# Reordered opening and moved sums in an adaptive-norm transformer block in split fp32

## The chip, the cores and the metric

One core of a Trainium2 chip runs the whole program. The metric is device microseconds of one launch, the median of several runs. The engines are named as in the profile: PE is TensorE (PEld its weight loads), DVE is VectorE, ACT is ScalarE, POOL is GpSimd, SP is the queue that issues most DMAs.

## The reference

S = 2048 tokens of width 256. Six vectors `sa, ca, ga, sb, cb, gb` come from `silu(c) @ wmod`. Cut to what matters:

```
h = layernorm(x) * (1 + ca) + sa
q, k, v = split(rms(h) @ w_qkv.T);  q = rms(q);  k = rms(k)
w = exp(k)
y = sigmoid(q) * cumsum(w * v) / (cumsum(w) + 1e-6)
u, g = split(y @ w_swiglu.T)
x = x + ga' * (h + (u * silu(g)) @ w_out.T)
h = layernorm(x) * (1 + cb) + sb
x = x + gb' * (h + (silu(h @ w_gate.T) * (h @ w_up.T)) @ w_down.T)
```

`ga'` and `gb'` are the gates with their magnitude kept at 0.25 or more. The two cumulative sums run over all tokens; all arithmetic is fp32.

## The kernel before, in words

The tokens are cut into four chunks of 512. Each matrix operand is split into a high part, rounded to fp32r, and a low part, the rest, and each product is made of three: high by high, low weight by high, high weight by low. ScalarE rounds the high parts, VectorE (for activations) and GpSimd (for weights) subtract to get the low parts.

After an opening come eight blocks of eight hidden tiles: block 0 is the mixer (MIX) of chunk 0, then follow MIX 1, FFN 0, MIX 2, FFN 1, MIX 3, FFN 2, FFN 3. The loop on every engine goes over t = 8b + j. For a tile TensorE makes the gate and the up product (12 products of 512 columns, L444 to L449), ScalarE takes silu (L677), VectorE multiplies (`mul_tile`, L976), ScalarE rounds (`hi_tile`, L683), VectorE subtracts (`lo_tile`, L981), and TensorE makes the down product of the tile two places back (12 products of 256 columns, L466 to L468). Gate and up banks are two each, so tile t's up product waits for `lo_tile(t - 2)`. At a block's start the two output banks are taken out by VectorE (`take_out`, L954) and the first down product waits for that (L461).

In these tiles the work of later chunks is placed by hand, with conditions on b and j, in one order for each engine, tied by semaphores. In blocks 1 and 3 (`PROJECT_IN`) chunk 2 and 3 are projected: h is transposed at j = 4, k is projected at j = 5 and q at j = 6; `sum_of_squares` (L890 to L892) adds the two feature tiles of the squares in a bank and splits the sum. TensorE may write q's second tile into that bank only when k's split sum has been taken from it. In blocks 0, 2 and 4 (`SCAN_IN`) the rms factors come from logarithm and exponential (table load at L767, back at L778), then `norm` (L882), `sum_weights` (a scan, L905, and a copy of its last column), `denominator` (L922), `recip_guess` (L614, L616), `den_by_guess` (L929), `numerator` (a scan, L912), GpSimd's `guess_times_num` (L1203), `finish_y` (L936) and `y_low` (L942). The denominator's reciprocal g is a guess d^-1 with one Newton step: y = (d g - 2) (num g) with the sign of num turned.

The opening (DMA queue L278 to L296; TensorE L473 to L504; ScalarE L685 to L739; VectorE L983 to L1052; GpSimd L1205 to L1234) does for chunk 0 the modulation products, layer norm, rms, transposes, projections, sums and y, and for chunk 1 h and the k and q projections. `keep_warm` is filler: products whose result nobody reads. fp32 products (ones, modulation, transposes) are two instructions each.

Of the kernel before, what the change touches and what calls it, by code (L numbers as in the profile page):

```python
# [74 lines left out]
WARM = 7  # L75
# [8 lines left out]
def adaln_kernel(nc, x_d, c_d, wmod_d, wqkv_d, wmix_up_d, wmix_out_d, wffn_up_d, wffn_down_d, out_d):  # L84
# [3 lines left out]
    with ctx:  # L88
# [186 lines left out]
        @block.sync  # L275
        def _(sp):

            sp.dma_start(c_sb[:, :], c_d).then_inc(c_in, 16)  # L278
            tok_v = x_d.rearrange("a (c t p) d -> p (a c) t d", p=P, t=TT)
            sp.dma_start(tok[:, 0, 0:2], tok_v[:, 0, 0:2]).then_inc(tok_first_in[0], 16)  # L280
            for part in range(3):
                sp.dma_start(wqkv_raw[:, part], wqkv_d[:, part]).then_inc(wqkv_in[part], 16)
                if part == 0:
                    sp.dma_start(wmod[:, 2], wmod_d[:, 2]).then_inc(wmod_in[2], 16)
                    sp.dma_start(wmod[:, 3:6], wmod_d[:, 3:6]).then_inc(wmod_in[3], 16)
            sp.dma_start(tok[:, 1], tok_v[:, 1]).then_inc(tok_in[1], 16)
            sp.dma_start(up_raw[MIX][:, 0:2], wmix_up_d[:, 0:2]).then_inc(up_first_in, 16)
            sp.dma_start(down_raw[MIX][:, 0:2], wmix_out_d[:, 0:2]).then_inc(down_first_in, 16)
            sp.dma_start(up_raw[MIX][:, 2:J], wmix_up_d[:, 2:J]).then_inc(up_rest_in, 16)
            sp.dma_start(down_raw[MIX][:, 2:J], wmix_out_d[:, 2:J]).then_inc(down_rest_in, 16)  # L290
            half = J // 2
            for n in range(2):
                sp.dma_start(up_raw[FFN][:, n * half:(n + 1) * half], wffn_up_d[:, n * half:(n + 1) * half]).then_inc(ffn_in, 16)
            sp.dma_start(down_raw[FFN][:, :, :], wffn_down_d).then_inc(ffn_in, 16)
            for c in range(2, NC):
                sp.dma_start(tok[:, c], tok_v[:, c]).then_inc(tok_in[c], 16)  # L296

            out_v = out_d.rearrange("a (c t p) d -> p (a c) t d", p=P, t=TT)
            for c in range(NC):
                for f in range(2):  # L300
                    sp.wait_ge(out_taken, 2 * BLOCKS.index((FFN, c)) + f + 1)
                    sp.dma_start(out_v[:, c, 2 * f:2 * f + 2], tok[:, c, 2 * f:2 * f + 2]).then_inc(stored, 16)
            sp.wait_ge(stored, 16 * 2 * NC)

        @block.tensor
        def _(pe):
            def modulation(m, part, bank, plus_one=False):

                pe.wait_ge(wmod_in[part], 16)
                if plus_one:  # L310
                    for half in range(2):
                        nc.tensor.matmul(bank[:, half * P:(half + 1) * P], ones[0:1, :], ones[0:1, :], start=half == 0, stop=False, skip_group_check=True)
                for k in range(KD):
                    last = nc.tensor.matmul(bank[:, 0:D], silu_c_wide[:, k, :], wmod[:, m, k, :], start=k == 0 and not plus_one,
                                            stop=k == KD - 1, skip_group_check=plus_one)
                last.then_inc(mod_ps_ok, 1)
# [158 lines left out]
            pe.wait_ge(wide_ok, KD)  # L475
# [57 lines left out]
        def _(act):  # L533
# [202 lines left out]
            for j in (3, 4, 5):  # L736
                split_up_hi(MIX, j)
# [3 lines left out]
            for t in range(NB * J + 1):  # L741
# [7 lines left out]
                if b == 0:  # L749
# [6 lines left out]
                    if j == 1:  # L756
                        split_down_hi(MIX, 4)
                        for n in (6, 7):
                            split_up_hi(MIX, n)
# [43 lines left out]
        def _(dve):  # L803
# [127 lines left out]
            def finish_y(c, f):  # L931

                settle()
                dve.wait_ge(ng_ok, KD * c + f + 1)
                bank = y_bank(c, f)[:, :]
                nc.vector.scalar_tensor_tensor(out=bank, in0=bank, scalar=-2.0, in1=v_fm[:, f, :],  # L936
                                               op0=ALU.add, op1=ALU.mult).then_inc(y_ok, 1)
# [76 lines left out]
            for t in range(TT // 2):  # L1014
                later(nc.vector.bn_stats(stats[:, t, :], tok[:, 1, t, :]))
            take_h(0)
            for t in range(TT // 2, TT):
# [25 lines left out]
            den_by_guess(0, 1)  # L1043
            numerator(0, 1)
            for f in range(KD):
                finish_y(0, f)
# [6 lines left out]
            for t in range(NB * J + 1):  # L1053
                b, j = divmod(t, J)
                if b >= 1 and j == 2 and b not in SCAN_IN:
                    take_out(b - 1)
                if t >= 1 and not split_early(t - 1):
# [19 lines left out]
                if b in SCAN_IN:  # L1077
                    c = SCAN_IN[b]
                    if j == (2 if b == 0 else 0):
                        norm("k", c, 0)  # L1080
                        norm("k", c, 1)
                        norm("q", c, 0)
                        if b == 0:
                            lo_tile(t)
                        sum_weights(c, 0)
                        norm("q", c, 1)
# [16 lines left out]
                    if j == (5 if b == 0 else 4):  # L1103
                        finish_y(c, 0)
                        finish_y(c, 1)
                        y_low(c, 0)
# [3 lines left out]
                if j == 1 and b - 1 in SCAN_IN and b >= 2:  # L1110
# [3 lines left out]
                if b in PROJECT_IN:  # L1114
# [6 lines left out]
                    if j == 6:  # L1121
                        sum_of_squares("k", PROJECT_IN[b])
# [11 lines left out]
        def _(pool):  # L1134
# [63 lines left out]
            def guess_times_num(c):  # L1198

                for f in range(KD):  # L1200
# [19 lines left out]
            pool.wait_ge(num_ok, 1)  # L1220
            split_up_lo(nc.gpsimd, pool.wait_ge, MIX, 2)
            guess_times_num(0)
# [9 lines left out]
            pool.wait_ge(v_used, 2 * KD)  # L1232
            for j in range(5, J):
                split_down_lo(nc.gpsimd, pool.wait_ge, MIX, j)  # L1234
            guess_times_num(1)
# [58 lines left out]
```

## Time and profile before

| | |
|---|---|
| median of 3 runs | 344.9 us (342.57, 344.90, 344.95) |
| profiled execution, its own time | 343.66 us |
| its span | 341.9 us |
| PE busy | 333.8 us, 98% |
| DVE, ACT, POOL busy | 211.9, 171.5, 107.8 us |
| ACT busy from 40 to 50 us | 9.94 us |
| DMA in the first four slices of 8.5 us | 251, 410, 417, 184 GB/s |

The profiled execution is one of several; what is worked out from its rows belongs to its 343.66 us, of which 1.8 us lie outside the span. The share of busy time says how little room TensorE has; an engine with a lower share can still decide when TensorE goes on.

### The profile page before, as it was taken

Reading aid. Unit: us, or ns where it says so; the run is one execution under the profiler, and the core shown is the slowest. Engines: PE = TensorE matmul, PEld = TensorE weight load, DVE = VectorE, ACT = ScalarE, POOL = GpSimd, SP = SyncE. Lnnn points to the kernel's source line nnn. Section 1 sums busy time; section 2 is a strip of 40 time slices with the busy share of each in tenths; the row PEclk is TensorE's granted clock in tenths of the full one; section 3 lists DMA queues with packets and bytes.
Section 4 is the critical chain, followed back from the end, with each engine's and each line's share of the span. In section 5 each row is a group of like instructions: output and inputs, shape, how many; then the busy total and the mean of one; then the engine's idle time right before and its main releaser. Section 6 shows DMA issues by size and latency. Waiting matters only on the chain.

```text
span 341.9 us, 4938 instructions
## 1 busy us (share of the span) xinstructions
PE 333.8 (98%) x1858; PEld 287.4 (84%) x1858; DVE 211.9 (62%) x394; ACT 171.5 (50%) x328; POOL 107.8 (32%) x105
## 2 busy tenths in 40 slices
PE   7998999999999999999999999999999999999996
PEld 6965878888898887888888887888888888888885
DVE  3699899965557478985652558993633364254333
ACT  4688998465475586333533477242522233342330
POOL 1575790595889940215350000310000000000000
PEclk9999999999999999999999999999999999999999
DMA  7995000000000000000100000000100000001001
GB/s 251 410 417 184 0 0 2 0 3 0 3 0 1 2 0 2 0 0 2 61 1 2 1 2 0 0 2 0 63 0 0 2 1 0 2 1 63 0 0 63
DMA packets 6488, 13.17 MB, mean 39 GB/s; under 512 B 576, under 2 KB 4672, under 8 KB 5952
## 3 DMA queue, kind: packets, MB, share of 16 engines
q1 hardware_dynamic: 5904, 12.06, 9.4%
q10 hardware_dynamic: 560, 0.79, 0.7%
q8 instruction: 15, 0.25, 0.3%
q14 instruction: 9, 0.07, 0.1%
HBM read 10.75 MB, written 2.10 MB: 38 GB/s over the span
## 4 chain that ended last, share of the span: by engine, by line
PE 65%; DVE 11%; ACT 10%; issue 6%; POOL 2%; DVEq 0%; POOLq 0%; ACTq 0%
PE out_ps L466 7%; PE out_ps L468 7%; PE out_ps L467 7%; PE up_ps L444 7%; PE gate_ps L445 7%; PE gate_ps L444 7%; PE gate_ps L449 7%; PE up_ps L449 7%; PE up_ps L445 7%; DVE k_sum L905 2%; PE tr_ps L339 2%; ACT hid_hi L683 1%; ACT silu L677 1%; POOL v_fm L1203 1%; ACT L767 1%
## 5 line engine op out<-in xcount | busy, mean ns | idle before, releaser
L976 DVE TENSOR_TENSOR up_ps<-up_ps,silu 128x512 f32<-128x512 f32 x64 | 44.5, 696 | 67.8 <-PE up_ps L449 66.7
L683 ACT ACTIVATE hid_hi<-up_ps 128x512 fp32r<-128x512 f32 x64 | 38.3, 599 | 61.6 <-DVE up_ps L976 61.6
L677 ACT ACTIVATE silu<-gate_ps 128x512 f32<-128x512 f32 x64 | 38.4, 600 | 56.3 <-PE gate_ps L449 56.3
L981 DVE TENSOR_TENSOR hid_lo<-up_ps,hid_hi 128x512 fp32r<-128x512 f32 x64 | 43.7, 684 | 24.5 <-ACT hid_hi L683 24.5
L466 PE MATMUL out_ps<-mix_down_hi,hid_hi 128*128 128x256 f32 x128 | 36.4, 284 | 0.3 <-DVE tok L954 0.3
L468 PE MATMUL out_ps<-ffn_down_hi,hid_lo 128*128 128x256 f32 x128 | 36.2, 283 | 0.0
L467 PE MATMUL out_ps<-ffn_down_lo,hid_hi 128*128 128x256 f32 x128 | 36.2, 283 | 0.0
L468 PE MATMUL out_ps<-mix_down_hi,hid_lo 128*128 128x256 f32 x128 | 36.2, 283 | 0.0
L467 PE MATMUL out_ps<-mix_down_lo,hid_hi 128*128 128x256 f32 x128 | 36.2, 283 | 0.0
L466 PE MATMUL out_ps<-ffn_down_hi,hid_hi 128*128 128x256 f32 x128 | 36.1, 282 | 0.0
L1203 POOL TENSOR_TENSOR v_fm<-v_fm,k_sum 128x512 f32<-128x512 f32 x8 | 11.2, 1394 | 61.5 <-DVE carry L914 59.2
L444 PE MATMUL up_ps<-x_hi,ffn_up_hi 128*128 128x512 f32 x64 | 25.5, 398 | 0.5 <-DVE hid_lo L981 0.5
L466 PEld LDWEIGHTS out_ps<-mix_down_hi,hid_hi 128*128 128x128 f32 x128 | 24.4, 191 | 1.8 <-issue 0.7
L466 PEld LDWEIGHTS out_ps<-ffn_down_hi,hid_hi 128*128 128x128 f32 x128 | 24.4, 191 | 1.2
L467 PEld LDWEIGHTS out_ps<-ffn_down_lo,hid_hi 128*128 128x128 f32 x128 | 24.4, 191 | 1.2
L467 PEld LDWEIGHTS out_ps<-mix_down_lo,hid_hi 128*128 128x128 f32 x128 | 24.4, 191 | 1.1
L444 PE MATMUL gate_ps<-y_hi,mix_up_hi 128*128 128x512 f32 x64 | 25.3, 396 | 0.0
L445 PE MATMUL gate_ps<-x_hi,ffn_up_lo 128*128 128x512 f32 x64 | 25.3, 395 | 0.0
L445 PE MATMUL gate_ps<-y_hi,mix_up_lo 128*128 128x512 f32 x64 | 25.2, 394 | 0.0
L444 PE MATMUL up_ps<-y_hi,mix_up_hi 128*128 128x512 f32 x64 | 25.1, 393 | 0.1
L444 PE MATMUL gate_ps<-x_hi,ffn_up_hi 128*128 128x512 f32 x64 | 25.2, 394 | 0.0
L445 PE MATMUL up_ps<-x_hi,ffn_up_lo 128*128 128x512 f32 x64 | 24.9, 390 | 0.0
(208 smaller groups left out, 780.6 us busy)
## 6 DMA issues: line engine op xcount, KB each, us to landing
ffn_up_raw<-wffn_up SPq DMA_DIRECT2D x2, 1024.0 KB, 16.6
out<-tok SPq DMA_DIRECT2D x8, 256.0 KB, 2.3
tok<-x SPq DMA_DIRECT2D x3, 512.0 KB, 20.6
mix_up_raw<-wmix_up SPq DMA_DIRECT2D x1, 1536.0 KB, 11.7
ffn_down_raw<-wffn_down SPq DMA_DIRECT2D x1, 1024.0 KB, 19.6
wqkv_raw<-wqkv SPq DMA_DIRECT2D x3, 256.0 KB, 7.6
wmod<-wmod SPq DMA_DIRECT2D x1, 768.0 KB, 7.4
mix_down_raw<-wmix_out SPq DMA_DIRECT2D x1, 768.0 KB, 12.8
```

The source lines that it names most:

```text
L339: last = nc.tensor.transpose(tr_ps[f][:, t * P:(t + 1) * P], src[:, t, f * P:(f + 1) * P], ident[:, :])
L444: nc.tensor.matmul(bank[:, :], hi[:, j, k, which, :], src_hi[:, k, :], start=k == 0, stop=False)
L445: nc.tensor.matmul(bank[:, :], lo[:, j, k, which, :], src_hi[:, k, :], start=False, stop=False)
L449: last = nc.tensor.matmul(bank[:, :], hi[:, j, k, which, :], src_lo[:, k, :], start=False, stop=k == KD - 1)
L466: nc.tensor.matmul(bank[:, cols_t], hid_hi[:, s, rows], hi, start=j == 0 and tt % 2 == 0, stop=False, skip_group_check=True)
L467: nc.tensor.matmul(bank[:, cols_t], hid_hi[:, s, rows], lo, start=False, stop=False, skip_group_check=True)
L468: last = nc.tensor.matmul(bank[:, cols_t], hid_lo[:, s, rows], hi, start=False, stop=j == J - 1, skip_group_check=True)
L677: nc.scalar.activation(silu[:, t % 2, :], gate_ps[t % 2][:, :], ACT.Silu).then_inc(silu_ok, 1)
L683: nc.scalar.activation(hid_hi[:, t % HS_SLOTS, :], up_ps[t % 2][:, :], ACT.Copy).then_inc(hid_hi_ok, 1)
L976: nc.vector.tensor_tensor(up_ps[t % 2][:, :], up_ps[t % 2][:, :], silu[:, t % 2, :], ALU.mult).then_inc(hid_ok, 1)
L981: nc.vector.tensor_tensor(hid_lo[:, s, :], up_ps[t % 2][:, :], hid_hi[:, s, :].bitcast(f32), ALU.subtract).then_inc(hid_lo_ok, 1)
L1203: nc.gpsimd.tensor_tensor(v_fm[:, f, :], v_fm[:, f, :], k_sum_of(c, f), ALU.mult).then_inc(ng_ok, 1)
```

## The change

It changes the order of work and a few waits. One arithmetic step of chunk 0 is regrouped: for feature tile 1, the factor (d g - 2) is multiplied by g on VectorE, and then by the numerator, where before GpSimd multiplied the numerator by g. The later counts of `ng_ok` go down by one accordingly.

```diff
-WARM = 7
+WARM = 8
   SP queue: c, x[0] first half, then
-    wqkv[0], wmod[2], wmod[3:6], wqkv[1], wqkv[2], x[1]
+    wqkv[0], wmod[2], wmod[3:6], x[1], wqkv[1], wqkv[2]
   TensorE, modulation:
-    pe.wait_ge(wmod_in[part], 16)
     if plus_one: (two one-row products into the bank)
+    pe.wait_ge(wmod_in[part], 16)
     for k in range(KD):
+        pe.wait_ge(wide_ok, k + 1)
-pe.wait_ge(wide_ok, KD)             (ahead of the first modulation)
   ScalarE, ahead of y_high(0) and in block 0, j == 1:
-    for j in (3, 4, 5): split_up_hi(MIX, j)     ...  for n in (6, 7):
+    for j in (3, 4): split_up_hi(MIX, j)        ...  for n in (5, 6, 7):
   VectorE, opening:
-    bn_stats of 2 of chunk 1's tiles, take_h(0), the other 2
+    bn_stats of 3 of chunk 1's tiles, take_h(0), the last
     den_by_guess(0, 0); den_by_guess(0, 1)
+    settle()
+    bank = y_bank(0, 1)[:, :]
+    later(nc.vector.scalar_tensor_tensor(out=bank, in0=bank, scalar=-2.0, in1=k_sum_of(0, 1), op0=ALU.add, op1=ALU.mult))
     numerator(0, 1)
-    for f in range(KD): finish_y(0, f)
+    finish_y(0, 0)
+    dve.wait_ge(num_ok, KD)
+    nc.vector.tensor_tensor(bank, bank, v_fm[:, 1, :], ALU.mult).then_inc(y_ok, 1)
   VectorE, blocks:
+    if b in PROJECT_IN and j == 6: sum_of_squares("k", ...)   (ahead of lo_tile(t - 1); was behind mul_tile(t))
     norm("q", c, 0)
+    norm("q", c, 1)
     ...
     sum_weights(c, 0)
-    norm("q", c, 1)
     denominator(c, 0)
     if j == (5 if b == 0 else 4): finish_y(c, 0); finish_y(c, 1)
+    if j == (6 if b == 0 else 4):
         y_low(c, 0); y_low(c, 1)
-    if j == 1 and b - 1 in SCAN_IN and b >= 2: take_x(...)
+    if j == 2 and b - 1 in SCAN_IN and b >= 2: take_x(...)
   GpSimd:
     scale_by_rms(1)
-    pool.wait_ge(num_ok, 1)
+    pool.wait_ge(den_ok, KD)
     split_up_lo(MIX, 2)
-    guess_times_num(0)
+    guess_times_num(0, (0,))
+    pool.wait_ge(y_ok, KD)
     split_up_lo(MIX, 3)
     ...
-    pool.wait_ge(v_used, 2 * KD)
+    guess_times_num(1)
     for j in range(5, J): split_down_lo(MIX, j)
-    guess_times_num(1)
     modulate(2)
```

## Rows read from the trace of the kernel before

**Rows 1.** Waits of PE, 39 to 342 us: us in total, times, longest.

```profile
PE up_ps L444 <- DVE hid_lo L981: 0.5, 2, 0.3
...
PE tr_ps L425 <- DVE ss_lo L892: 0.3, 1, 0.3
```

**Rows 2.** Timeline of PE, 0 to 12 us: start, us, what, [idle before].

```profile
1.45 3.36 PE L330 MATMUL out_ps<-ones 128*128 128x128 f32 x14 [1.45 <-DVE minus_half L990]
5.34 1.19 PE L312 MATMUL gate_ps<-ones 1*128 1x128 f32 x4 [0.53 <-DMA wmod<-wmod]
6.45 3.54 PE L314 MATMUL gate_ps<-wmod,silu_c_wide 128*128 128x256 f32 x8
9.83 1.03 PE L314 MATMUL out_ps<-wmod,silu_c_wide 128*128 128x256 f32 x4
```

**Rows 3.** The DMAs of wqkv by tile (issue times), and by issue (us to landing).

```profile
L282 SPq DMA_DIRECT2D wqkv_raw<-wqkv x3: 459/497/543, 1.6 to 3.6; - x3
...
wqkv_raw<-wqkv SPq DMA_DIRECT2D x3, 256.0 KB, 7.6
```

**Rows 4.** Timeline, 25 to 48 us, and L922 by source (ns, min/median/max).

```profile
29.97 1.28 POOL L251 TENSOR_TENSOR mix_up_lo<-mix_up_raw,mix_up_hi 128x512 fp32r<-128x512 f32 x1
...
30.75 1.66 DVE L922 SCALAR_TENSOR_TENSOR gate_ps<-q_fm,k_sum 128x512 f32<-128x512 f32 x2
...
33.05 1.10 PE L370 MATMUL tr_ps<-h_lo,wqkv_hi 128*128 128x512 f32 x2
...
38.09 1.72 PE L330 MATMUL up_ps<-ident 128*128 128x128 f32 x14
...
38.24 0.70 DVE L936 SCALAR_TENSOR_TENSOR gate_ps<-gate_ps,v_fm 128x512 f32<-128x512 f32 x1 [0.85 <-POOL v_fm L1203]
38.85 1.45 DVE L942 TENSOR_TENSOR y_lo<-gate_ps,y_hi 128x512 fp32r<-128x512 f32 x2
...
39.63 0.47 PE L444 MATMUL gate_ps<-y_hi,mix_up_hi 128*128 128x512 f32 x1
...
L922 DVE SCALAR_TENSOR_TENSOR gate_ps<-q_fm,k_sum x2: 685/870/1055, 30.7 to 31.7; 128x512 f32<-128x512 f32 x2
```

**Rows 5.** Timeline of ACT, DVE and POOL, 43 to 82 us.

```profile
45.72 1.22 ACT L663 ACTIVATE mix_up_hi<-mix_up_raw 128x512 fp32r<-128x512 f32 x2
...
50.53 1.28 DVE L882 TENSOR_TENSOR k_fm<-k_fm,tr_ps 128x512 f32<-128x512 f32 x2 [0.61 <-ACT tr_ps L580]
...
60.35 2.96 POOL L255 TENSOR_TENSOR mix_down_lo<-mix_down_raw,mix_down_hi 128x256 fp32r<-128x256 f32 x3 [8.30 <-DVE v_fm L899]
...
61.66 1.06 DVE L929 TENSOR_TENSOR tr_ps<-q_fm,k_sum 128x512 f32<-128x512 f32 x1
...
70.63 0.59 ACT L683 ACTIVATE hid_hi<-up_ps 128x512 fp32r<-128x512 f32 x1
```

**Rows 6.** Timeline of PE around 63 and 72 us (tiles 5 and 7).

```profile
63.36 0.50 PE L444 MATMUL up_ps<-y_hi,mix_up_hi 128*128 128x512 f32 x1
...
72.12 0.50 PE L444 MATMUL up_ps<-y_hi,mix_up_hi 128*128 128x512 f32 x1
```

**Rows 7.** Timeline of POOL and DVE, 79 to 104 us.

```profile
79.71 1.04 POOL L1146 TENSOR_TENSOR h_rms<-h_rms,minus_half 128x4 f32<-128x4 f32 x1
...
82.85 1.13 DVE L855 TENSOR_SCALAR hs_tok<-x_tok,h_rms 128x256 f32<-128x256 f32 x4
```

**Rows 8.** Timeline of DVE and PE around 110 us (block 1).

```profile
109.68 0.69 DVE L892 TENSOR_TENSOR ss_lo<-tr_ps,ss_hi 128x512 fp32r<-128x512 f32 x1
...
110.43 0.50 PE L365 MATMUL tr_ps<-h_hi,wqkv_hi 128*128 128x512 f32 x1
```

**Rows 9.** Timeline of DVE and PE in block 2.

```profile
124.04 1.28 DVE L905 TENSOR_TENSOR_SCAN k_sum<-one_col,carry,k_fm 128x512 f32<-128x512 f32 x1 [0.33 <-ACT k_fm L601]
...
134.26 0.50 PE L444 MATMUL up_ps<-x_hi,ffn_up_hi 128*128 128x512 f32 x1 [0.25 <-DVE hid_lo L981]
```

**Rows 10.** Timeline of PE in block 3.

```profile
166.37 0.36 PE L466 MATMUL out_ps<-mix_down_hi,hid_hi 128*128 128x256 f32 x1 [0.32 <-DVE tok L954]
```

More of the change, by code:

```diff
@@ L280, in _ @@
             sp.dma_start(tok[:, 0, 0:2], tok_v[:, 0, 0:2]).then_inc(tok_first_in[0], 16)
-            for part in range(3):
+            sp.dma_start(wqkv_raw[:, 0], wqkv_d[:, 0]).then_inc(wqkv_in[0], 16)
+            sp.dma_start(wmod[:, 2], wmod_d[:, 2]).then_inc(wmod_in[2], 16)
+            sp.dma_start(wmod[:, 3:6], wmod_d[:, 3:6]).then_inc(wmod_in[3], 16)
+            sp.dma_start(tok[:, 1], tok_v[:, 1]).then_inc(tok_in[1], 16)
+            for part in (1, 2):
                 sp.dma_start(wqkv_raw[:, part], wqkv_d[:, part]).then_inc(wqkv_in[part], 16)
[L283 to L286, printed above, removed]
             sp.dma_start(up_raw[MIX][:, 0:2], wmix_up_d[:, 0:2]).then_inc(up_first_in, 16)
@@ L474, in _ @@
             keep_warm(out_ps[0], WARM)
-            pe.wait_ge(wide_ok, KD)
             modulation(1, 0, gate_ps[1], plus_one=True)
@@ L735, in _ @@
                 split_down_hi(MIX, j)
-            for j in (3, 4, 5):
+            for j in (3, 4):
                 split_up_hi(MIX, j)
@@ L757, in _ @@
                         split_down_hi(MIX, 4)
-                        for n in (6, 7):
+                        for n in (5, 6, 7):
                             split_up_hi(MIX, n)
@@ L933, in finish_y @@
                 settle()
-                dve.wait_ge(ng_ok, KD * c + f + 1)
+                dve.wait_ge(ng_ok, KD * c + f + (1 if c == 0 else 0))
                 bank = y_bank(c, f)[:, :]
@@ L1013, in _ @@
             dve.wait_ge(tok_in[1], 16)
-            for t in range(TT // 2):
+            for t in range(TT - 1):
                 later(nc.vector.bn_stats(stats[:, t, :], tok[:, 1, t, :]))
             take_h(0)
-            for t in range(TT // 2, TT):
+            for t in range(TT - 1, TT):
                 later(nc.vector.bn_stats(stats[:, t, :], tok[:, 1, t, :]))
@@ L1043, in _ @@
             den_by_guess(0, 1)
+            settle()
+            bank = y_bank(0, 1)[:, :]
+            later(nc.vector.scalar_tensor_tensor(out=bank, in0=bank, scalar=-2.0, in1=k_sum_of(0, 1), op0=ALU.add, op1=ALU.mult))
             numerator(0, 1)
-            for f in range(KD):
-                finish_y(0, f)
+            finish_y(0, 0)
+            dve.wait_ge(num_ok, KD)
+            nc.vector.tensor_tensor(bank, bank, v_fm[:, 1, :], ALU.mult).then_inc(y_ok, 1)
             for f in range(KD):
@@ L1056, in _ @@
                     take_out(b - 1)
+                if b in PROJECT_IN and j == 6:
+                    sum_of_squares("k", PROJECT_IN[b])
                 if t >= 1 and not split_early(t - 1):
@@ L1109, in _ @@
                     ln1_stats(PROJECT_IN[b + 1])
-                if j == 1 and b - 1 in SCAN_IN and b >= 2:
+                if j == 2 and b - 1 in SCAN_IN and b >= 2:
                     take_x(BLOCKS[b - 2][1])
@@ L1121, in _ @@
                     if j == 6:
-                        sum_of_squares("k", PROJECT_IN[b])
                         sum_of_squares("q", PROJECT_IN[b])
@@ L1196, in gate_of, with guess_times_num @@
                 link(nc.gpsimd.tensor_tensor(gate, gate, sign, ALU.mult))
-            def guess_times_num(c):
-                for f in range(KD):
+            def guess_times_num(c, tiles=range(KD)):
+                for f in tiles:
                     pool.wait_ge(num_ok, KD * c + f + 1)
```

## The prediction, made before the changed kernel was run

> **What bounds the kernel now.** I read the views in this order: the busy table of the page, the waits of TensorE, the timeline of the opening, then the timelines of the blocks where TensorE stands. The busy table (above) gives TensorE 333.8 of 341.9 us, so only what stops or delays TensorE counts. After the first hidden tile, at 39.63 us, the view of waits charges it with 0.5 us for VectorE's low part of the hidden and 0.3 for the split sum of squares [rows 1], beside one wait of 0.3 for the take-out of a bank [rows 10]. The reader is to see that this is an understatement. In the timeline products of 512 columns last 0.39 us, overlap, and follow each other every 0.227; a stand is what lies between two starts beyond that, and the first product behind it lasts 0.50 instead of 0.39 and costs 0.11 more [rows 6, 8]. So read, tile 5 loses 0.22 us at 63.36 and tile 7 loses 0.37 at 72.12; block 1 loses 0.37 at 110.43, block 2 about 0.52 at 134.26, block 3 0.55 at 166.37 [rows 6, 8 to 10]. Blocks 3 and 4 repeat the patterns of 110.43 and 134.26, as the program is the same there. Ahead of 39.63 us TensorE partly runs filler (10 and 14 keep-warm products), so there the chain of h, then that of y, decides.
>
> **Opening, up to the normalised h.** Seven keep-warm calls are 14 products in 3.36 us; TensorE then stands 0.53 us for the modulation weights, and only then runs the four one-row products that wait for nothing [rows 2]. Their pitch is 0.214 us (3.36 less the tail of the last, over 14). With eight calls the filler ends at 5.03 instead of 4.60; the one-row products follow at once, and the first modulation product starts at about 6.02 instead of 6.45: 0.43 earlier. The waits moved behind are met by then (the weights' landing released the row at 5.34). The wait for the wide copy of silu(c) now comes per half; nothing stands there, price 0. But the eight modulation products take 3.54 us and the next four 1.03 [rows 2]: 0.43 us each at first and 0.22 from about 9.6 us on, so the clock rises from its lower level (1.2 GHz) to 2.4 GHz there. If it rises at the same instant, 0.43 us of the stream moved from the slow to the fast side is worth half, 0.22 us. TensorE is busy without a gap from there to the transposes of h, so these, and all of the opening behind them, come 0.22 earlier. Bounds: 0 and 0.43; value 0.22.
> The page of the Trainium skill "TensorE: Matmul & The Clock Gate" (Part 1) says the array starts throttled, sustained activity releases it, and the point differs from run to run. The row agrees that it starts slow. By that rule the filled 0.53 us could bring the rise forward; that is a rival below.
>
> **DMA order.** Tokens of chunk 1 go ahead of the q and v weights, past two transfers of 256 KB, and delay them by their own 512 KB. The three weight parts are issued from 1.6 to 3.6 us and land 7.6 us later [rows 3]; with the token issue (0.5 to 1 us, estimated from the issues of these rows) and its bytes ahead (about 1.3 us at the 410 GB/s in the table) they land near 13. They are first read after h's high part is taken, past 16 us. Price 0, some 3 us of cover. Three instead of two statistics run before VectorE's take of h: one more 0.37 us inside a wait, price 0, and the gain behind it also meets a wait for ScalarE.
>
> **Chunk 0's low weight split.** In the trace GpSimd splits tile 2 at 29.97 (1.28 us) while VectorE forms the two denominators from 30.75 [rows 4]. Of these the shortest took 685 ns and the other 1055 [rows 4]: 0.37 lost. Moving the split behind both denominators gives it back: the low parts of h come 0.37 earlier, the second product from them no longer stands (two products in 1.10 us, not 0.62 [rows 4]), and TensorE reaches its last filler 0.4 earlier, at 37.7. What is late next is y, which is bound by ScalarE's logarithm and exponential and gains nothing here.
> "SBUF — State Buffer" of the Trainium skill ("Who interferes with whom") says a VectorE instruction with two SBUF inputs waits for a GpSimd one that started first. The trace agrees (1055 against 685 ns).
>
> **Last product of chunk 0.** Before: scan, finish tile 0, wait for GpSimd's product of v and the guess, finish tile 1 at 38.24 to 38.94, y's low part at 38.85 (two in 1.45), first hidden product at 39.63, just when the filler of 1.72 us from 38.09 ends [rows 4]. After: VectorE does one operation more (0.70 us [rows 4]) ahead of the scan, then scan, finish tile 0, and a plain product, with no wait for GpSimd (0.85 in this chain). By steps: the guess products end at 35.4, the added one at 36.1, scan and carry at 37.5, tile 0 at 38.1 to 38.2, tile 1 at 38.8. So y's last tile is 0.15 earlier, but its first some 0.75 later, which ScalarE's shorter queue (two weight splits instead of three) just fits. y's low part starts at 38.8 and the first hidden tile at 39.50: 0.13 gained (bounds -0.3 if the pipelined operations settle slowly, and 0.3). With the 0.22, hidden tile 0 starts at about 39.3.
>
> **Block 0.** (a) The weight split taken off ScalarE before y goes ahead of tile 1's high part. Splits cost 0.52 in a row (two in 1.22 [rows 5]), and ScalarE is full from there to the two rms factors (9.94 of the 10 us from 40 to 50, in the table), for which VectorE waits 0.61 before it normalises k at 50.53 [rows 5]. So that chain is 0.51 later; less the 0.13 it inherits, 0.38. (b) The second norm of q now stands ahead of the scan: same work, but it had filled the settling time between copy and denominator (scan, 0.15 copy, then start), so 0.17 more. Together the second denominator is 0.55 later, and the table load, silu and product of tile 3 with it. (c) GpSimd's three late splits (2.96 us from 60.35) move behind the guess products; the product at 61.66 that took 1.06 beside them [rows 5] takes 0.69: 0.2 back, as the high part is then late next. The low part of tile 3 is thus 0.35 to 0.4 later, so tile 5's stand grows by about 0.38. (d) y's low parts move behind tile 6's product. That frees 1.2 us of VectorE before the low part of tile 5, but its high part is only made at 70.63 to 71.23, behind ScalarE's take of y [rows 5]; so the gain is 0.15. Tile 7 starts at 72.35 instead of 72.12 [rows 6], before the common 0.22. Block 0 thus eats what the opening brought: net 0 by tile 7 (bounds -0.5 and +0.5). y's low part is ready near 74, asked for near 76.
> GpSimd's moved splits (2.2 to 3 us) now delay h of chunk 2. Its rms was ready at 80.75, VectorE took it at 82.85 [rows 7]: cover 2.1 us, and VectorE has 1 us more before TensorE asks for the emptied bank (about 86.1: 72.12 plus three rounds of 4.2 us and the rest of the round). Price 0, cover 3.1 us in all.
>
> **Blocks 1 and 3, sum of squares of k.** It ended at 109.68 + 0.69 and TensorE's second q product started at 110.43 [rows 8]: that is the stand. Now it goes ahead of the low part and the product of tile 14, which had VectorE wait for TensorE; its input is ready at about 105.9, its path of 2.1 us (three operations of 0.69 and their settling) ends near 108.1. Tile 13's low part moves from 106.5 to 108, tile 14's product from 107.6 to 108.7; they are asked for past 111. The stand goes: 0.37 us each, 0.74 (bounds 0.4 and 0.8).
> **Blocks 2 and 4, norm of q.** VectorE stands 0.33 before the scan at 124.04 [rows 9]. The norm (0.60) fills it, the scan starts 0.21 later, and the denominator, relieved of the norm, 0.20 earlier. Tile 19's stand at 134.26 shrinks by 0.20 in total: 0.40 for two blocks (bounds 0 and 0.6).
> **Block 3, low part of x.** It stands ahead of the take-out of the banks, for which TensorE stands 0.32 at 166.37 [rows 10], 0.55 with the first product's extra. Behind tile 26's product it delays nobody; take-out ends 1 us before it is asked for. 0.55 (bounds 0.3 and 0.6). Block 5 has the same move and no stand: 0.
>
> **Sum.** -0.35 opening, +0.36 block 0, -0.37, -0.20, -0.92, -0.20 for blocks 1 to 4: -1.7 us. The profiled execution took 343.66 us (span 341.9), so 342.0. It lies 1.2 us under the median of 344.9, and the three runs spread over 2.4; the sum is made against the profiled one.
>
> **Rivals.** (1) The clock rises earlier because TensorE no longer stands at 4.8. For it: the slow stretch reaches 8 us into constant work after that gap; against: the gap was short. If it rises before the modulation, eight products at 0.22 instead of 0.43 save up to 1.7, held back by landings; the transposes come about 1.3 earlier instead of 0.22: 340.9. It would also explain the spread of the runs. (2) The stands are passed on: one engine's order is as full as before, and TensorE waits for the next item (tile 14's product, the high part, silu). For it: block 0 above, and VectorE full there; against: in blocks 1 and 3 it had idle time. Only a fifth of the gain remains: 343.3. (3) Slower: GpSimd's late splits. If they and the products behind them cost more than the 3.1 us of cover, every further us stands in TensorE at the first down product of block 1. At 4.8 us late the gain is gone, at 6 the time is 344.9, at 7 slower. For it: GpSimd operations near VectorE scans stretch; against: 2.2 to 3 us is the work moved, and GpSimd had 0.4 idle there.
>
> **Chances.** Forecast 0.52, earlier clock 0.25, passed on 0.17, slower 0.06. The range 340.4 to 343.5 holds the forecast with its bounds, most of (1) and (2). 1% is about what a measurement of this kernel can tell; against the median of 344.9 the border is 341.5. Below it lie (1) and a fifth of the forecast: faster 0.33, same 0.63, slower 0.04.
>
> **What would show it.** First modulation product near 6.0 and no gap before it; first denominator at 0.69 us; first hidden product at 39.2 to 39.4; tile 5's stand grown to about 0.6; no stand at q's second product in blocks 1 and 3, none at the first down product of block 3; a smaller one at tile 19. Wrong it would be if the opening moved by over 0.7 us (clock), or if tile 7 came over 0.5 late or early.

## The result, and the profile after

The changed kernel took 342.43 us (median of 14 runs, 340.80 to 343.06), the kernel before, on the same chip, 343.99 (14 runs, 341.85 to 345.56). The ratio is 0.9946, interval 0.9929 to 0.9963: 0.54% faster. The forecast of -1.7 us against the 343.66 of the profiled execution is a ratio of 0.9951. The absolute time came 0.4 higher than the 342.0 given: 0.3 of it is that the execution profiled of before lay that much under the median of its kernel over 14 runs, and 0.1 is missing gain (1.56 between the medians). PE is busy for 332.9 of 341.2 us (333.8 of 341.9 before); the profiled execution took 343.01 us, the upper end of its runs.

The opening comes first. The timeline of TensorE in the changed kernel, which answers to [rows 2] (its line numbers are one higher, for the one-row products one lower):

```profile
1.45 3.79 PE L331 MATMUL out_ps<-ones 128*128 128x128 f32 x16 [1.45 <-DVE minus_half L990]
5.17 0.71 PE L311 MATMUL gate_ps<-ones 1*128 1x128 f32 x4
5.80 1.13 PE L315 MATMUL gate_ps<-wmod,silu_c_wide 128*128 128x256 f32 x4
8.15 1.72 PE L315 MATMUL gate_ps<-wmod,silu_c_wide 128*128 128x256 f32 x4 [1.22 <-DMA wmod<-wmod]
9.67 1.91 PE L315 MATMUL out_ps<-wmod,silu_c_wide 128*128 128x256 f32 x4
...
16.10 1.04 PE L340 MATMUL tr_ps<-ident,hs_tok 128*128 128x128 f32 x8
```

The row of the page with the clock, in tenths of full speed by slices of 8.5 us (before, all forty digits are 9; the row has no record ahead of the first rise and shows full speed there, so the slow stretch up to it is read from the durations of products, 0.43 us each instead of 0.22):

```profile
PEclk9799999999999999999999999999999999999999
```

The stand before the one-row products is gone, and four modulation products take 1.13 us: the engine is at 2.4 GHz, where before it was at 1.2. It then runs out of weights and stands 1.22 us, and the next four take 1.72: the clock has fallen. By the trace's clock record it rose at 5.14, fell at 8.55 and rose again at 11.96, against one rise at 9.62 before. The transposes of h start at 16.10, before at 15.13. So in this execution the opening lost 0.97 us, and the blocks behind it had to earn that back.

Chunk 0's last products, the timeline from 31 us [rows 4]:

```profile
31.69 1.30 DVE L922 SCALAR_TENSOR_TENSOR gate_ps<-q_fm,k_sum 128x512 f32<-128x512 f32 x2
33.08 1.30 POOL L251 TENSOR_TENSOR mix_up_lo<-mix_up_raw,mix_up_hi 128x512 fp32r<-128x512 f32 x1 [2.14 <-DVE gate_ps L922]
...
36.29 0.70 DVE L1046 SCALAR_TENSOR_TENSOR gate_ps<-gate_ps,k_sum 128x512 f32<-128x512 f32 x1
...
36.90 1.27 DVE L912 TENSOR_TENSOR_SCAN v_fm<-one_col,carry,v_fm 128x512 f32<-128x512 f32 x1
...
38.73 1.72 PE L331 MATMUL up_ps<-ident 128*128 128x128 f32 x14
38.90 0.69 DVE L1050 TENSOR_TENSOR gate_ps<-gate_ps,v_fm 128x512 f32<-128x512 f32 x1
39.02 1.20 ACT L623 ACTIVATE y_hi<-gate_ps 128x512 fp32r<-128x512 f32 x2 [0.42 <-DVE gate_ps L936]
39.65 1.29 DVE L942 TENSOR_TENSOR y_lo<-gate_ps,y_hi 128x512 fp32r<-128x512 f32 x2
...
40.45 0.47 PE L445 MATMUL gate_ps<-y_hi,mix_up_hi 128*128 128x512 f32 x1
```

The two denominators last 1.30 us together (1.66 before), no row waits for GpSimd's product, and the first hidden product comes 24.35 us after the transposes of h (40.45 less 16.10; before 39.63 less 15.13 = 24.50).

The waits of TensorE from 39 us on [rows 1], one row in block 0, and its rows at the five places where it stood before (tiles 5, 7 and 19, q's second product, block 3's first down product) [rows 6, 8 to 10]:

```profile
PE up_ps L445 <- DVE hid_lo L981: 0.8, 3, 0.4
PE tr_ps L426 <- DVE ss_lo L892: 0.3, 1, 0.3
```

```profile
49.58 0.50 PE L426 MATMUL tr_ps<-ss_hi,ones_r 128*128 128x512 f32 x1 [0.27 <-DVE ss_lo L892]
...
63.84 0.39 PE L450 MATMUL gate_ps<-y_lo,mix_up_hi 128*128 128x512 f32 x1
64.63 0.50 PE L445 MATMUL up_ps<-y_hi,mix_up_hi 128*128 128x512 f32 x1 [0.40 <-DVE hid_lo L981]
...
73.27 0.50 PE L445 MATMUL up_ps<-y_hi,mix_up_hi 128*128 128x512 f32 x1
...
110.87 0.62 PE L371 MATMUL tr_ps<-h_lo,wqkv_hi 128*128 128x512 f32 x2
111.33 0.39 PE L366 MATMUL tr_ps<-h_hi,wqkv_hi 128*128 128x512 f32 x1
...
134.78 0.50 PE L445 MATMUL up_ps<-x_hi,ffn_up_hi 128*128 128x512 f32 x1 [0.17 <-DVE hid_lo L981]
...
166.18 0.39 PE L450 MATMUL up_ps<-y_lo,mix_up_hi 128*128 128x512 f32 x1
166.41 0.28 PE L467 MATMUL out_ps<-mix_down_hi,hid_hi 128*128 128x256 f32 x1
```

Read as in the prediction (start less the start before, less 0.227, plus 0.11 where the first product lasts 0.50): tile 5 now stands 0.67 us (64.63 - 63.84 - 0.23 = 0.56, and 0.11), before 0.22; tile 7 0.26, before 0.37; tile 19 0.43, before 0.52. q's second product and block 3's first down product follow their predecessors without a gap. The take-out's wait is no longer in the list. The wait of 0.3 for the split sum of squares still is, as it was never the stand in question: it lies in block 0, at 49.58 here and at 48.77 before, 0.27 both times, and the change doesn't touch it. Of the stand at q's second product in block 1 the list of before has nothing.

From the starts of the first hidden products of the blocks, the whole difference of the two profiled executions (us):

| stretch | before | after | difference | forecast |
|---|---|---|---|---|
| start to transposes of h | 15.13 | 16.10 | +0.97 | -0.22 |
| transposes to hidden tile 0 | 24.50 | 24.35 | -0.15 | -0.13 |
| tile 0 to tile 7's up product | 32.48 | 32.82 | +0.34 | +0.36 |
| from there to the end of block 1 | 44.93 | 44.51 | -0.42 | -0.37 |
| block 2 | 36.86 | 36.66 | -0.20 | -0.20 |
| block 3 | 42.52 | 41.56 | -0.96 | -0.92 |
| block 4 | 36.88 | 36.66 | -0.22 | -0.20 |
| tiles 40 to 63 | 98.00 | 98.01 | 0 | 0 |

All behind the transposes sums to -1.61 (forecast -1.46); all with the opening to -0.64. The medians differ by 1.56.

### The profile page after: what moved, and what is told of

It is laid out like the page before. It is cut to its first block, busy times and chain, and to the rows that moved or that the text cites. A ratio compares the mean times of both kernels' runs of the same rounds, so it can differ in the third digit from the quotient of the medians.

```text
span 341.2 us, 4943 instructions
## 1 busy us (share of the span) xinstructions
PE 332.9 (98%) x1860; PEld 287.9 (84%) x1860; DVE 211.2 (62%) x395; ACT 171.6 (50%) x328; POOL 106.3 (31%) x104
## 4 chain that ended last, share of the span: by engine, by line
PE 76%; ACT 10%; DVE 8%; DMA 2%; issue 2%; POOL 1%; ACTq 0%; DVEq 0%
PE out_ps L469 8%; PE out_ps L468 8%; PE out_ps L467 8%; PE up_ps L445 7%; PE gate_ps L446 7%; PE up_ps L446 7%; PE up_ps L450 7%; PE gate_ps L445 7%; PE gate_ps L450 7%; DVE k_sum L905 2%; DMA wmod<-wmod 2%; PE tr_ps L340 2%; DVE q_fm L922 1%; ACT silu L677 1%; DVE k_fm L882 1%
## 5 line engine op out<-in xcount | busy, mean ns | idle before, releaser
L1209 POOL TENSOR_TENSOR v_fm<-v_fm,k_sum 128x512 f32<-128x512 f32 x7 | 9.8, 1407 | 66.1 <-DVE carry L914 66.0
L467 PEld LDWEIGHTS out_ps<-ffn_down_hi,hid_hi 128*128 128x128 f32 x128 | 24.4, 191 | 1.2
L468 PEld LDWEIGHTS out_ps<-ffn_down_lo,hid_hi 128*128 128x128 f32 x128 | 24.4, 191 | 1.2
L467 PEld LDWEIGHTS out_ps<-mix_down_hi,hid_hi 128*128 128x128 f32 x128 | 24.4, 191 | 1.1
L468 PEld LDWEIGHTS out_ps<-mix_down_lo,hid_hi 128*128 128x128 f32 x128 | 24.4, 191 | 1.1
```

The costliest lines, as they stand in the source:

```text
L467: nc.tensor.matmul(bank[:, cols_t], hid_hi[:, s, rows], hi, start=j == 0 and tt % 2 == 0, stop=False, skip_group_check=True)
L468: nc.tensor.matmul(bank[:, cols_t], hid_hi[:, s, rows], lo, start=False, stop=False, skip_group_check=True)
L1209: nc.gpsimd.tensor_tensor(v_fm[:, f, :], v_fm[:, f, :], k_sum_of(c, f), ALU.mult).then_inc(ng_ok, 1)
```

## The experiments

All were timed beside the kernel before on the same chip as they; for the two with a single run no ratio is given. "T to 0" is transposes of h to hidden tile 0, "0 to 7" is hidden tile 0 to tile 7's up product. All diffs are against the changed kernel unless they say otherwise.

| kernel | ratio to before | interval | transposes | T to 0 | 0 to 7 | tile 5 | clock up at |
|---|---|---|---|---|---|---|---|
| before | 1 | | 15.13 | 24.50 | 32.48 | 0.22 | 9.62 |
| changed | 0.9946 | 0.9929, 0.9963 | 16.10 | 24.35 | 32.82 | 0.67 | 5.14, down 8.55, 11.96 |
| VectorE's blocks only | 0.9949 | 0.9922, 0.9977 | 15.69 | 24.50 | 32.57 | 0.42 | 10.79 |
| split back | 0.9917 | 0.9880, 0.9954 | 15.76 | 24.36 | 32.33 | 0.16 | 4.70, down 8.12, 11.53 |
| norm back (one run) | | | 15.78 | 24.38 | 32.78 | 0.62 | 4.60, down 8.02, 11.43 |
| opening only | 0.9981 | 0.9963, 0.9999 | 14.96 | 24.37 | 32.22 | 0 | 9.42 |
| splits behind exp | 0.9983 | 0.9958, 1.0007 | 15.23 | 24.38 | 34.46 | 2.2 | 9.96 |
| split back, weight first | 0.9902 | 0.9873, 0.9932 | 15.47 | 24.38 | 32.30 | 0.15 | 10.45 |
| the same, norm back | 0.9878 | 0.9853, 0.9904 | 13.18 | 24.38 | 32.12 | 0 | 5.71 |
| seven filler calls | 0.9942 | 0.9919, 0.9965 | 15.78 | 24.39 | 32.82 | | 4.84, down 8.26, 11.67 |
| before, weight first | 0.9989 | 0.9960, 1.0019 | 15.02 | 24.51 | 32.50 | | 9.45 |
| early low split (one run) | | | 15.92 | 24.43 | 32.85 | | 4.59, down 8.01, 11.42 |

**VectorE's blocks only.** The opening, ScalarE's and GpSimd's order as before; of the change only the moves in VectorE's blocks:

```diff
 as in the kernel before: WARM, SP's order, modulation, chunk 0's products, ScalarE's and GpSimd's order
 as changed: sum_of_squares("k"), norm("q", c, 1), y_low, take_x in VectorE's blocks
```

> The kernel before with only the four moves on VectorE in the blocks (sum of squares of k, norm of q, y's low part, low part of x); opening, ScalarE and GpSimd as before. If the stands are what these moves take away (my theory), TensorE's start of tile 63 less that of tile 0 falls by 1.5 us: 0.37 to 0.4 each in blocks 1 and 3, 0.2 each in blocks 2 and 4, 0.55 in block 3, and block 0 stays within 0.2. The opening stays as before, 24.5 us from the transposes of h to tile 0. Ratio to the kernel before 0.995 to 0.996. If the stands are passed on to the next item (rival), less than 0.8 us of the 1.5 comes.

342.23 us (10 runs) against 344.11 (28): -1.9, by the ratio -1.75. From tile 0 on it is 1.73 faster: +0.09, -0.43, -0.20, -0.96, -0.23. So these moves are nearly all of the gain, and the stands weren't passed on. Tile 5's stand is 0.42 instead of 0.22; of the four moves the norm is the one that lies ahead of it.

**Split back.**

```diff
-for j in (3, 4): split_up_hi(MIX, j)        ...  for n in (5, 6, 7):
+for j in (3, 4, 5): split_up_hi(MIX, j)     ...  for n in (6, 7):
```

> The changed kernel with ScalarE's split of up-weight tile 5 back ahead of y's high part. Theory: this split delays the rms factors by 0.4 to 0.5 us and makes tile 5's stand grow from 0.2 to 0.67; with it back the stand is 0.2 to 0.3, and since ScalarE waited 0.42 us for y there, tile 0 starts no later against the transposes (at most 0.1). Tile 7 is 0.35 to 0.45 us earlier against the transposes than in the changed kernel; ratio to before 0.993. Rival: the added 0.17 of the norm of q and VectorE's order hold tile 3's low part, then the stand stays above 0.5 and nothing is gained.

341.62 us (7 runs). Tile 5's row:

```profile
63.31 0.62 PE L450 MATMUL gate_ps<-y_lo,mix_up_hi 128*128 128x512 f32 x2
63.81 0.50 PE L445 MATMUL up_ps<-y_hi,mix_up_hi 128*128 128x512 f32 x1
```

The stand is 0.16 instead of 0.67, block 0 shorter by 0.49, and transposes to tile 0 stay at 24.36. So the move of the split cost 0.5 us and bought nothing in the traces: y's high parts don't need it.

**Norm back.** In block 0 alone, q's second norm behind the scan again.

```diff
-norm("q", c, 1)
+if b > 0: norm("q", c, 1)
 sum_weights(c, 0)
+if b == 0: norm("q", c, 1)
```

> The changed kernel with the second norm of q back in its old place in block 0 alone. Theory: the second denominator of chunk 1 and with it silu and low part of tile 3 come 0.15 to 0.2 us earlier against tile 0; tile 5's stand falls from 0.67 to about 0.5, tile 8 starts 0.15 to 0.2 earlier against tile 0 (35.6 instead of 35.75). Rival: the stand is set by ScalarE's order alone, and it stays at 0.67.

342.69 us in one run. Tile 5 stands 0.62, only 0.05 less than with the norm in its new place, and not the 0.5 expected. The scan moved earlier, beside a GpSimd split (0.75 us from 53.52), and lasted longer than the 1.27 of the others; that this ate the rest is argued from the one row.

```profile
53.94 1.42 DVE L905 TENSOR_TENSOR_SCAN k_sum<-one_col,carry,k_fm 128x512 f32<-128x512 f32 x1
```

**Opening only.** Opening, DMA order and GpSimd's order as changed; VectorE's blocks and ScalarE's splits as before.

```diff
 as changed: WARM, SP's order, modulation, chunk 0's products, GpSimd's order
 as in the kernel before: sum_of_squares, norm, y_low, take_x, ScalarE's splits
```

> The changed kernel with its opening (eight keep-warm calls, waits, DMA order, chunk 0's last product, GpSimd's order) and without the moves in the blocks, ScalarE's split among them. Theory: transposes to tile 0 take 24.35 us, 0.15 less than before, the blocks as before; the start of the transposes hangs on when the clock rises and on the landing of the second modulation weight, so the single time can lie 1 us to either side; over the runs the opening is worth 0.1 to 0.6 us, ratio 0.998 to 1.0. Rival: the filled gap makes the clock rise earlier for good, then the ratio is 0.996 or lower and transposes start near 14 us.

343.36 us (10 runs) against 344.11, by the ratio -0.65. Its profiled execution has the late rise, and so shows what the filled gap is worth without a change of clock:

```profile
5.16 1.22 PE L311 MATMUL gate_ps<-ones 1*128 1x128 f32 x4
6.31 3.51 PE L315 MATMUL gate_ps<-wmod,silu_c_wide 128*128 128x256 f32 x8
9.66 1.03 PE L315 MATMUL out_ps<-wmod,silu_c_wide 128*128 128x256 f32 x4
```

The first modulation product starts 0.14 earlier than before, not 0.43. In block 0 GpSimd's splits behind the guess products give back 0.26 (32.48 to 32.22), forecast 0.2.

**Splits behind exp.** ScalarE's last splits go behind the rms factors, so that VectorE needn't wait for these.

```diff
-for n in (5, 6, 7): split_up_hi(MIX, n)    (j == 1)
+for n in (6, 7): split_up_hi(MIX, n)       (j == 2, behind the exponential; tile 5 ahead of y again)
```

> The changed kernel with ScalarE's split of up-weight tile 5 ahead of y, and those of tiles 6 and 7 only behind the exponentials of q in block 0. Theory: the rms factors of chunk 1 then wait for TensorE's sums and not for ScalarE, 1 us earlier, and the stands of tiles 5 and 7 (0.67 and 0.26 us) go: tile 8 starts 0.7 to 0.9 us earlier against the transposes than in the changed kernel, ratio to before 0.992. Rival (contention): GpSimd's low splits then run beside VectorE's scans and denominators, which have two inputs in SBUF; each that meets one lasts 0.3 to 1 us longer, and less than half of the gain comes, with durations of 1.0 us and more at the denominators.

343.74 us (10 runs; one of 347.61 is left out of the ratio). The theory fell and the rival, contention, held. The split weights come later, GpSimd's low splits with them, and these now run while VectorE makes the second denominator and scales the tokens of chunk 2:

```profile
55.64 2.29 POOL L251 TENSOR_TENSOR mix_up_lo<-mix_up_raw,mix_up_hi 128x512 fp32r<-128x512 f32 x1 [6.75 <-ACT mix_up_hi L663]
...
57.14 1.34 DVE L922 SCALAR_TENSOR_TENSOR q_fm<-q_fm,k_sum 128x512 f32<-128x512 f32 x1
58.41 3.20 DVE L848 TENSOR_SCALAR x_tok<-tok,mean_var,rstd 128x256 f32<-128x256 f32 x4
...
65.42 0.50 PE L445 MATMUL up_ps<-y_hi,mix_up_hi 128*128 128x512 f32 x1 [1.92 <-DVE hid_lo L981]
```

In the changed kernel these two last 0.69 and 1.38 us. The stretch grows by 2.5 us in one chain and ends as a stand at tile 5; block 0 is 1.6 longer. "SBUF — State Buffer" of the Trainium skill ("Who interferes with whom") says that a tensor_scalar in a two-port mode, too, takes the pair that VectorE shares with GpSimd, and that the one that issued first holds it. The rows agree: the scaling has one tensor input, and 1.38 us became 3.20; GpSimd's own split took 2.29 instead of about 1.3. Which mode the scaling ran in no row shows.

**Split back, weight first.** The second modulation's weight, for which TensorE stood 1.22 us, goes third on SP's queue instead of third on ScalarE's.

```diff
-sp: wqkv[0], wmod[2], wmod[3:6], x[1] ...   act: wmod[1], wmod[0]
+sp: wmod[0], wmod[2], wqkv[0], wmod[3:6], x[1] ...   act: wmod[1]
 ScalarE: tile 5's split back ahead of y
```

> The kernel with ScalarE's split back ahead of y, and the second modulation weight (256 KB) loaded third on SyncE's queue, ahead of the k weights and the third modulation weight, instead of third on ScalarE's queue. Theory: when the clock rises before the modulation, TensorE runs ahead of this weight, stands 1.1 to 1.2 us, and the clock falls again for 3.4 us, so the early rise is lost; with the weight there by 7 us the stand is at most 0.3 us, the clock stays up, and the transposes of h start near 14 us; with a late rise nothing changes against the run that had one (14.96). Median 0.3 to 0.8 us below the kernel with the split alone, ratio to before 0.988 to 0.991. Rival: the rise and fall have nothing to do with that stand (the clock falls again without it), or all transfers share the engines and the weight lands no earlier; then the ratio stays 0.991 to 0.993 and a stand above 0.8 us is seen again after an early rise.

341.54 us (6 runs: 339.74, 339.91, and four from 341.50 to 341.96) against 344.45. The profiled execution is one of the upper four and has one late rise, at 10.45. The ratio lies in the range of the theory, but its interval (0.9873 to 0.9932) holds the rival's too, and the median is that of the split alone (341.62, on another chip): that the weight order pays by itself is not shown.

**The same, norm back.** The edit of before, and in block 0 the norm behind the scan.

> As the kernel with the second modulation weight first, and in block 0 alone the second norm of q back between the copy and the denominator. Theory: moved ahead of the scan it costs 0.15 to 0.2 us there, as the settling between copy and denominator is no longer filled; back in place, silu of tile 3 comes 0.15 to 0.2 earlier against tile 0, which TensorE no longer waits for, since tile 5's stand is already gone; the only place it can show is tile 7's stand (0.26 with its ramp), which falls to 0.1 or less. From tile 0 to tile 8: 35.26 less 0.1 to 0.2. Ratio as for the other within 0.001. Rival: the norm in its new place spares VectorE a wait and costs nothing; then silu of tile 3 moves by less than 0.05.

339.64 us (6 runs: four from 339.49 to 339.64, 340.76, 341.48) against 344.45: 1.2% faster than before, and its interval lies below that of the change. Its opening:

```profile
5.16 0.96 PE L312 MATMUL gate_ps<-ones 1*128 1x128 f32 x4
6.05 1.99 PE L316 MATMUL gate_ps<-wmod,silu_c_wide 128*128 128x256 f32 x8
7.88 1.03 PE L316 MATMUL out_ps<-wmod,silu_c_wide 128*128 128x256 f32 x4
...
13.18 1.04 PE L341 MATMUL tr_ps<-ident,hs_tok 128*128 128x128 f32 x8
```

Eight products in 1.99 us without a gap, the clock stays at 2.4 GHz from 5.71 on, and the transposes start at 13.18, 2.3 before those of the kernel above (15.47). The norm is worth the other 0.18 (0 to 7: 32.12, not 32.30): the second denominator comes 17.40 after tile 0 instead of 17.58, and tile 5 no longer stands. The other 1.7 us between the medians of these two kernels isn't the norm: four of six executions lie in the lower group here, two of six there. This is the one profiled execution in which the clock rose early and stayed up. Its rise, at 5.71, is also later than the 4.6 to 5.1 of those that fell, so one execution doesn't separate the missing stand from the later rise.

**Seven filler calls.**

```diff
-WARM = 8
+WARM = 7
```

> The changed kernel with seven keep-warm calls instead of eight. Theory: without the eighth call the one-row products start 0.43 earlier and TensorE then stands for the first modulation weight, which lands near 5.2; the first modulation product starts at 5.5 to 5.9 instead of 6.3 at the slow clock, worth 0.2 us or nothing, ratio 0.993 to 0.996. Rival (filled gap): the eighth call is what lets the clock rise early; without it the executions with an early rise vanish and the median is 0.5 us or more above the changed kernel's, ratio 0.996 to 0.998.

342.36 us (7 runs), the time of the changed kernel. In its profiled execution the clock rises early with seven calls too, and the same stand follows:

```profile
5.41 1.13 PE L315 MATMUL gate_ps<-wmod,silu_c_wide 128*128 128x256 f32 x4
7.84 1.70 PE L315 MATMUL gate_ps<-wmod,silu_c_wide 128*128 128x256 f32 x4 [1.30 <-DMA wmod<-wmod]
```

So the early rise doesn't need the eighth call, and no gain by that call is seen.

**Before, weight first.** The kernel before with the DMA order of the weight alone:

```diff
 (against the kernel before)
-sp: wqkv[0], wmod[2], wmod[3:6], wqkv[1] ...   act: wmod[1], wmod[0]
+sp: wmod[0], wmod[2], wqkv[0], wmod[3:6], wqkv[1] ...   act: wmod[1]
```

> The kernel before, with one edit: the weights of the second modulation (of the scale) are taken from ScalarE's queue and put third on SyncE's, ahead of the projection weights, with the third part behind them. Theory: the early weight is worth something only where TensorE is fast early. With seven filler calls and the stand of 0.53 us at 4.8 us, the kernel before may also see its clock rise at 5 us in some executions; then the weight that lands at about 7 instead of 7.8 keeps it up and saves near 2 us, as in the changed kernel. If that happens in a part of the executions only, the ratio is 0.995 to 0.999, and the times fall in two groups about 1.5 to 2 us apart. Rival: without the stand filled the clock never rises before 9 us, TensorE comes to the second weight late anyway, and the time is that of the kernel before: ratio 0.999 to 1.001, second modulation at 8.2 to 8.3 us, transposes of h at 15.1 to 15.7.

343.52 us (10 runs) against 343.82 (13). The interval holds both 1 and the theory's 0.995, so the time decides nothing. The clock does tell something. An execution in which it falls back for 3.4 us shows a mean of 0.993 to 0.995 over its span (3.4 us at half speed in 341 is 0.005; up to 0.002 more comes from a last microsecond at the lower clock): so it is in all five profiled executions with the fall, and in none of the others, which show 0.998 to 1.000. By this mark:

| kernels | executions with the fall | their median | the others' median |
|---|---|---|---|
| before, in these experiments | 11 of 55 | 344.61 | 344.01 |
| changed | 3 of 14 | 343.01 | 342.11 |
| the seven other kernels without the weight first | 13 of 46 | | |
| weight first (three kernels) | 0 of 22 | | |

So the kernel before has early rises and falls too, about as often as the changed one, and with the weight first there was none, where the share of all the others (27 of 115) would have given about five. That a held early rise pays in the kernel before is not shown: its profiled execution had the late rise.

The mark shows a fall, not an early rise that holds. For that there is an estimate. Behind the transposes the profiled executions of all kernels hardly differ but by what was changed (98.0 us for tiles 40 to 63, 24.35 to 24.51 to tile 0), so the difference between two executions of one kernel is put down to the opening. The kernel before has executions down to 341.85, 1.8 us under the profiled one, which puts the transposes near 13.3; "split back" has 339.53, 2.7 under, near 13.0. That is the 13.18 of the held early rise above. So early rises that hold are likely in kernels with the old weight order too; no profiled execution shows one there.

**Early low split.** GpSimd's low split of weight tile 2 beside the denominators again.

```diff
-pool.wait_ge(den_ok, KD)
+pool.wait_ge(num_ok, 1)
 split_up_lo(MIX, 2)
```

> The changed kernel, with GpSimd's low split of the mixer's weight tile 2 put back to where it runs beside VectorE's two denominators of chunk 0. Theory of the prediction: one of the two denominators lasts 1.05 us again (0.65 each in the changed kernel), the low parts of h come 0.37 later, TensorE reaches its last filler 0.4 later, and still the first hidden product comes 24.35 us after the transposes of h (24.3 to 24.4), since y decides there. Rival: the shortened denominators are what brings the 0.15; then it is 24.5 us or more, as in the kernel before. Time within 0.3 us of the changed kernel's either way, which one look can't tell.

342.93 us in one run. The denominators' durations (min, median, max, ns):

```profile
L922 DVE SCALAR_TENSOR_TENSOR gate_ps<-q_fm,k_sum x2: 687/873/1059, 31.5 to 32.5; 128x512 f32<-128x512 f32 x2
```

0.37 us is lost again, and the last filler starts 22.92 us after the transposes instead of 22.63, but tile 0 after 24.43 instead of 24.35: at most 0.08 of the 0.37 reaches TensorE. That is just outside the 24.3 to 24.4 expected and under the rival's 24.5: in the main y decides there, as the theory said, as far as one execution tells.

## Why the prediction was right, and where it wasn't

**Blocks 1 to 4** were right in size: -0.42, -0.20, -0.96, -0.22 against 0.37, 0.20, 0.92, 0.20, and with VectorE's moves alone they give nearly all of the result. In blocks 1 and 3 the mechanism was right too. In block 2 the place was half wrong: tile 19's stand, which was to shrink by 0.20, shrank from 0.52 to 0.43, and the rest came from a small stand at tile 18's up product that the prediction had not seen. In the kernel before:

```profile
129.54 0.50 PE L444 MATMUL up_ps<-x_hi,ffn_up_hi 128*128 128x512 f32 x1
```

Its 0.50 is the mark of a stand; in the changed kernel the same product starts at 130.22, right behind its predecessor, and lasts 0.40. **"Passed on"** is refuted by the first experiment: q's second product and the down product of block 3 follow without a gap.

**Block 0** was right in sum (+0.34 for +0.36) and by its steps. Tile 5's stand is 0.22 before, 0.42 with VectorE's moves (+0.20, forecast 0.17), 0.16 with GpSimd's splits also behind (-0.26, forecast -0.2), 0.67 with ScalarE's split as well (+0.51, forecast 0.51 less 0.13). The 0.13 that the chain was to inherit from y didn't reach it; the stand was to be about 0.6. Tile 7's shrank by 0.11 (forecast 0.15). VectorE's wait for the rms factors grew as the step said, from 0.61 to 1.07:

```profile
51.80 1.28 DVE L882 TENSOR_TENSOR k_fm<-k_fm,tr_ps 128x512 f32<-128x512 f32 x2 [1.07 <-ACT tr_ps L580]
```

**GpSimd's late splits** had their cover. Its rms of chunk 2 is ready at 83.65 instead of 80.75 [rows 7], 2.1 us later beyond the 0.82 by which tile 0 is late here. VectorE takes it 0.35 later, and the take-out of the banks ends at 86.33, 0.97 before block 1's first down product. The slower rival's point was not reached.

```profile
82.61 1.04 POOL L1152 TENSOR_TENSOR h_rms<-h_rms,minus_half 128x4 f32<-128x4 f32 x1
...
84.00 1.13 DVE L855 TENSOR_SCALAR hs_tok<-x_tok,h_rms 128x256 f32<-128x256 f32 x4
85.05 1.28 DVE L954 TENSOR_TENSOR tok<-out_ps,tok 128x512 f32<-128x512 f32 x2
...
87.30 0.28 PE L467 MATMUL out_ps<-mix_down_hi,hid_hi 128*128 128x256 f32 x1
```

**Chunk 0's last product** gave 0.12 to 0.15 in every kernel that has it (24.35 to 24.39 for 24.50), forecast 0.13. The sign given, a first hidden product at 39.2 to 39.4, missed in the changed kernel's profiled execution (40.45) through the late transposes alone; with the transposes at 14.96 ("opening only") it is at 39.33. **The DMA order** cost nothing: from 11 to 39 us the list of TensorE's waits has one entry, 1.3 us for GpSimd's tokens, and none for a weight.

**The opening was wrong, in two steps.** The term "first modulation product at about 6.02, 0.43 earlier" was mis-sized. With the clock late in its rise the product starts at 6.31 (three kernels: 6.31 or 6.32): the one-row products start at 5.16, not at 5.03, and the modulation 1.15 behind them, not 0.99. The prediction had the filler of before end at 4.60; its own row gives 4.81 (1.45 and 3.36); with 0.43 more that is 5.24, as measured, and the one-row products start 0.08 before that end. The eighth call fills the gap of 0.53 but needs 0.43 of it itself. The 0.14 is worth some 0.07 at the rise, not 0.22. And the rival of the earlier clock had the right event and the wrong consequence. The prediction gave 340.9 for it, "held back by landings"; the landing did more than hold back. TensorE, fast, finished four products by 6.93, stood until the weight came at 8.15, and the clock fell for 3.4 us. The transposes then come at 15.76 to 16.10, 0.3 to 1.1 later than with the one late rise (14.96 to 15.47 with the changed opening; 15.02 to 15.69 with the old one), and the executions with the fall are 0.9 us slower than the others, not 1.1 faster. Nor is the event the change's doing: by the mark it is in 11 of 55 executions of the kernel before, and comes with seven filler calls. In the profiled executions the clock first rises at 4.6 to 5.7 or at 9.4 to 10.8. "TensorE: Matmul & The Clock Gate" of the Trainium skill (Part 1), which the prediction cited, has the point vary from run to run, and these rows agree. That the stand is what made the clock fall is argued from the five executions that had both (stands of 1.08 to 1.30 us) and from the one that had neither; nothing was run in which the stand alone was put in or taken out after the same rise.

The measured total still fits the sum of -1.7, in part by luck, as the blocks and chunk 0 gave 0.15 more than forecast and the opening about that much less: behind the transposes -1.61, and the medians' 1.56 leaves about nothing for it on average, the ratio (0.54% of 344 is 1.86) a gain of 0.25; the interval of 0.6 us either way spans both. The prediction's own sign of being wrong, an opening moved by over 0.7 us through the clock, did appear in the profiled execution (0.97), whose clock mark 3 of 14 share.

**Open:** what makes the clock rise early in one execution and late in the next, and what share of the early ones the weight order changes. The spread of the kernel before (341.85 to 345.56) is wider than the fall and the late rise together explain; the estimate above puts its lower end down to early rises that held, which no profiled execution of that kernel shows.

## What to carry to other kernels

Look in a full engine's order for an item that is asked for late and stands ahead of one that is asked for now: three kinds of such moves on VectorE gave nearly all of this gain, while a split moved on ScalarE, which had no slack, cost 0.5 us. Before moving a GpSimd or ScalarE item, list what VectorE runs beside it afterwards; durations of the same instruction doubled here. And where TensorE is fed by first transfers, order these by when a fast TensorE will ask, not by when the slow one of the profile did; what that is worth by itself is open here.

## What the runs showed of the hardware

- In five profiled executions a clock that had risen at 4.6 to 5.1 us fell again at 8.0 to 8.6, after a stand of TensorE of 1.1 to 1.3 us, and stayed at 1.2 GHz for 3.4 us; executions of the changed kernel with the mark of the fall took 0.9 us more at the median. In one without the stand (weight there, rise at 5.71) it stayed up, and the transposes came 2.3 us earlier than with one late rise.
- Beside GpSimd's splits VectorE's token scaling took 3.20 us instead of 1.38, its product from two SBUF operands 1.34 instead of 0.69, a scan 1.42 instead of 1.27; GpSimd's split took 2.29 instead of 1.30. The scan's 1.42 is one row.
- A product of 512 columns that starts behind a stand costs 0.11 us more (0.50 instead of 0.39), whichever wait it was. And the listed wait counts from the end of a product of 0.39, while the next could have started 0.227 after it, 0.16 earlier. So the listed wait of 0.40 at tile 5 is 0.67 in the block's length (0.40, 0.16 and 0.11).
